# A decoder block on one core: gathering, two norms, a recurrence and the projections merged into one stage, with three maximum banks

**Trace summary.** The page is one execution under the profiler, slowest core; times in us unless marked ns, Lnnn a source line. Parts: engine busy times, 40 slices in busy tenths (PEclk is TensorE's granted clock), DMA queues, the critical chain, the costliest instruction groups (busy, mean ns, idle before and its releaser), DMA issues. The chain is left out here.

```text
span 1853.7 us, 28810 instructions
## 1 busy us (share of the span) xinstructions
PE 1449.3 (78%) x9654; PEld 858.1 (46%) x9655; DVE 933.8 (50%) x2098; ACT 534.8 (29%) x909; POOL 275.5 (15%) x228
## 2 busy tenths in 40 slices
PE   7597978699960399999613474898989969999997
PEld 4376756355550278777512440233333324444444
DVE  2445554243337345545567945675747225636353
ACT  2022332322224233334311020153535532212221
POOL 0000000000047423331262300000000000000000
PEclk9598988899965599999855785698989989999999
DMA  4904120102137344442340029205050031000000
GB/s 150 181 36 47 23 25 1 46 12 78 47 114 260 126 136 145 145 142 75 119 131 0 1 55 141 79 1 58 1 58 1 1 135 50 12 0 11 0 11 11
DMA packets 68090, 123.60 MB, mean 67 GB/s; under 512 B 8413, under 2 KB 52390, under 8 KB 66854
## 3 DMA queue, kind: packets, MB, share of 16 engines
q1 hardware_dynamic: 59174, 108.83, 23.8%
q0 software_dynamic: 3072, 8.39, 1.3%
q10 hardware_dynamic: 5760, 5.25, 0.8%
HBM read 85.41 MB, written 36.70 MB: 66 GB/s over the span
## 5 line engine op out<-in xcount | busy, mean ns | idle before, releaser
L2057 DVE CUSTOM_DVE_ANT_0 c_masked<-c_bank,c_mask_q 128x512 f32<-128x512 f32 x256 | 172.6, 690 | 81.3 <-PE c_bank L1934 76.7
L2033 ACT ACTIVATE c_probs<-c_pair 128x1024 f32<-128x1024 f32 x128 | 128.8, 1023 | 136.0 <-PE c_pair L1963 136.0
L1934 PE MATMUL c_bank<-c_ks,c_qs 65*128 65x512 f16 x256 | 113.9, 448 | 33.9 <-PEq L47 20.1
L1346 PE MATMUL e_h<-e_xh,m_wh 128*128 128x128 f16 x640 | 128.8, 225 | 0.0
L1346 PE MATMUL e_h<-e_xl,m_wh 128*128 128x128 f16 x640 | 126.3, 221 | 0.0
L1346 PE MATMUL e_h<-e_xh,m_wl 128*128 128x128 f16 x640 | 126.2, 221 | 0.0
L2259 DVE CAST f_high<-f_hf 128x512 bf16<-128x512 f32 x96 | 44.4, 463 | 144.8 <-ACT f_hf L2240 143.7
L1398 ACT ACTIVATE e_hf<-e_h,e_b_in 128x128 f32<-128x128 f32 x320 | 91.3, 369 | 75.2 <-PE e_h L1346 75.1
L645 DVE TENSOR_REDUCE a_mx<-a_bank 128x4 f16<-128x512 f32 (+2 forms) x192 | 82.3, 466 | 59.8 <-PE a_bank L491 57.6
L1962 PE MATMUL c_pair<-c_mask_k,ident 128*128 128x512 f16 x256 | 100.9, 394 | 11.9 <-DMA c_ks<-k_parts 10.3
L1357 PE MATMUL e_y<-m_wh,e_hh 128*128 x320 | 89.8, 281 | 20.0 <-issue 15.4
(11 more groups left out here) (370 smaller groups left out, 3032.1 us busy)
## 6 DMA issues: line engine op xcount, KB each, us to landing
g_raw<-in_moe_w SPq DMA_DIRECT2D x32, 512.0 KB, 4.9
e_raw<-in_ffn_w SPq DMA_DIRECT2D x32, 352.0 KB, 3.3
ffn_high<-e_raw_high SPq DMA_DIRECT2D x32, 176.0 KB, 1.9
ffn_low<-e_raw_low SPq DMA_DIRECT2D x32, 176.0 KB, 2.0
f_wl<-ffn_low SPq DMA_DIRECT2D x1, 5632.0 KB, 22.6
x_slots<-x_zeros SPq DMA_DIRECT2D x1, 5120.0 KB, 17.1
e_xt<-x_slots SPq DMA_DIRECT2D x40, 128.0 KB, 2.0
y_slots<-e_y ACTq DMA_DIRECT2D x40, 128.0 KB, 3.4
```

The lines of the kernel that those rows point to most:

```text
L1346: last = pe.matmul(hb[half * GROUPS + g][:, n * P:(n + 1) * P], weights(ws, base + (c * HID + hc * P), P), xs[:, half, c * P:(c + 1) * P], ...
L1934: pe.matmul(banks[u % 2][:, :], stacks.q[0:MAX_ROW, half, h, t * P:(t + 1) * P], stacks.kk[0:MAX_ROW, half, h, :], start=True, stop=True). ...
L2033: act.activation(probs[:, n % 2, 2 * (p % 2):2 * (p % 2) + 2, :], pair[p % 2][:, :, :], ACT.Exp).then_inc(exp_done.sem, 1)
L2057: dve.tensor_tensor_reduce(masked[:, u % 2, :], banks[u % 2][:, :], mask_q[:, t, :], 1.0, MASKED, ALU.add, ALU.max, mx[:, t, h:h + 1]).the ...
```

**Old kernel.**

| | us |
|---|---|
| median of three executions (1851.5 to 1858.41) | 1857.38 |
| the profiled execution | 1855.7 |
| its span in the trace | 1853.7 |
| PE / DVE / ACT / POOL busy in the span | 1449.3 / 933.8 / 534.8 / 275.5 |
| from the end of the experts to the first masked maximum | 915 to 1136 |

**Reference program.**

```python
x = _layernorm(x + mixture(x))            # per token: the sum of two experts' rows, weighted
x = _layernorm(x + recurrence(x))         # y = Re(conv(filter, x) + last_conv * phazor^(t+1)) * gate
Q = split_heads(x @ W_q + b_q)            # 16 heads of 16
K = split_heads(ctx @ W_k + b_k)
V = split_heads(ctx @ W_v + b_v)
scores = jnp.where(mask == 0, -1e9, Q @ K^T / sqrt(16))
x = _layernorm(x + softmax(scores) @ V @ W_o + b_o)
```

**Change tried.** Three stages (`gather_and_norm`, `recurrence`, the second `split_projection`) become one, `settle_and_project`, in which all engines go through the batches in one interleaved order: N is the first norm of a batch, R the second, K and Q the projections. The norms are applied in place by ScalarE, as scale and shift. The mask's conversion moves to the start of `two_way_attention`; its result goes through DRAM. The first stack of Q and K is loaded inside the new stage. In the masked attention the maxima use three PSUM banks instead of two, and the scores three single banks instead of two pairs, with one exponential per 512 columns instead of one per 1024.

```diff
+class MaskReady:
...
+    def vector(self, dve):
+        dve.memset(self.ones16[:, :], 1.0).then_inc(self.ones_set, 1)
+        dve.wait_ge(self.loaded, 16)
+        dve.tensor_scalar(self.seen[:, :, :], self.mask[:, 1, :, :], 0.0, None, ALU.not_equal).then_inc(self.ready, 1)
+        for n in range(2):
+            dve.tensor_scalar(self.added[:, n, :, :], self.mask[:, n, :, :], 0.0, MASKED, ALU.is_equal, ALU.mult).then_inc(self.finished, 1)
...
+    def vector_end(self, dve):
+        dve.wait_ge(self.counted, 1)
+        dve.tensor_scalar(self.q_scale[:, :], self.bank[:, :], 1.0, DH ** -0.5, ALU.min, ALU.mult).then_inc(self.finished, 1)
...
+def two_way_attention(nc, k, w, x_slots, ready_dram):
...
             sp.dma_start(b_s[:, :], w["xa_bs"]).then_inc(weights, 16)
+            ready.sync(sp)
...
+            ready.sync_end(sp)
             sp.wait_ge(zeroed, 16)
...
             scores(0, True)
+            ready.tensor(pe)
...
             scores_left(0)
+            ready.vector(dve)
+            ready.vector_end(dve)
...
-def gather_and_norm(nc, k, w, m, y_slots, rot, cross, mask, halves):
...
-def recurrence(nc, k, rot, cross, mask):
...
-def cross_attention(nc, k, w, q_dram, k_dram, cross, halves, late):
...
+class Settled:
...
+    def vector_add(self, dve, i, t, y):
+        dve.tensor_tensor(self.tile(i, t), y, self.tile(i, t), ALU.add).then_inc(self.summed.sem, 1)
+        dve.wait_ge(self.summed.sem, self.summed.at(i, t + 1))
+        dve.bn_stats(self.stats[:, t, :], self.tile(i, t)).then_inc(self.described.sem, 1)
...
+    def pool(self, pool, i):
+        pool.wait_ge(self.var_ready.sem, self.var_ready.at(i, 2))
+        pool.tensor_tensor(self.rstd[:, i, :], self.var_eps[:, i, :], self.k["minus_half"][:, 0:TILES],
+                           ALU.pow).then_inc(self.rstd_ready.sem, 1)
+        pool.wait_ge(self.rstd_ready.sem, self.rstd_ready.at(i, 1))
+        pool.tensor_tensor(self.shift[:, i, :], self.neg_mean[:, i, :], self.rstd[:, i, :], ALU.mult).then_inc(self.shift_ready.sem, 1)
+    def scalar(self, act, i):
+        act.wait_ge(self.shift_ready.sem, self.shift_ready.at(i, 1))
+        for t in range(TILES):
+            act.activation(self.tile(i, t), self.tile(i, t), ACT.Identity, bias=self.shift[:, i, t:t + 1],
+                           scale=self.rstd[:, i, t:t + 1]).then_inc(self.normed.sem, 1)
+GOT = 3
+TURNED = ("N0", "N1", "R0", "N2", "R1", "N3", "R2", "R3")
+PROJECTED = ("K0", "K1", "K2", "Q0", "K3", "Q1", "Q2", "Q3")
+def settle_and_project(nc, k, w, m, y_slots, stacks, masks, ready_dram, halves, q_dram, k_dram):
...
+            stacks.set_edges(sp, k["edges"], 0)
+            store("K0")
+            load_ctx(2)
+            store("K1")
+            load_ctx(3)
+            store("K2")
+            store("Q0")
+            store("K3")
+            sp.wait_ge(stored[0].sem, stored[0].at(0, 16 * 2 * KD))
+            sp.wait_ge(stored[1].sem, stored[1].at(1, 16 * 2 * KD))
+            stacks.load(sp, 0, 0)
+            for name in ("Q1", "Q2", "Q3"):
+                store(name)
...
+            def gather(i):
+                if i >= GOT:
+                    pool.wait_ge(combined.sem, combined.at(i - GOT, CHOICES * TILES))
+                for t in range(TILES):
+                    for n in range(CHOICES):
+                        pool.indirect_dma_start(got[:, i % GOT, t, n, :], None, y_slots,
+                                                bass.IndirectOffsetOnAxis(ap=m["slot"][:, n, i * TILES + t:i * TILES + t + 1], axis=0)
+                                                ).then_inc(gathered[i], 16)
             def rotate(i):
+                pool.wait_ge(xT_ready.sem, xT_ready.at(TURNED.index(f"N{i}"), KD))
+                if i >= 2:
+                    pool.wait_ge(out_ready.sem, out_ready.at(i - 2, 2))
                 for c in range(KD):
                     for n in range(2):
+                        last = pool.tensor_tensor(turning[:, i % 2, n, c, 0:SEQ], k["xT"][:, c, batch_cols(i)], rot.wave[:, n, c, 0:SEQ], ALU.mult)
                     last.then_inc(u_ready.sem, 1)
+            rot.pool(pool)
+            for i in range(GOT):
+                gather(i)
+            for name in TURNED:
+                i = int(name[1])
+                if name[0] == "N":
+                    settled.pool(pool, i)
+                    if i == 0:
+                        pool.wait_ge(rot.tables_ready, 1)
+                    rotate(i)
+                    if i == 0:
+                        gather(GOT)
+                else:
+                    recurred.pool(pool, i)
...
+            def sums(i):
+                pe.wait_ge(m_ready.sem, m_ready.at(i, KD))
+                if i >= 1:
+                    pe.wait_ge(recurred.summed.sem, recurred.summed.at(i - 1, TILES))
                 for t in range(TILES):
                     tok = slice(t * P, (t + 1) * P)
                     for c in range(KD):
+                        for n, part in enumerate((turning[:, i % 2, 0, c, tok], turning[:, i % 2, 1, c, tok], rot.wave_c[:, c, tok])):
+                            last = pe.matmul(half_of(sum_bank, t)[:, c * P:(c + 1) * P], part, k["ident"][:, :], start=(n == 0), stop=(n == 2))
+                    if t % 2 == 1:
+                        last.then_inc(out_ready.sem, 1)
...
+            biases(0)
+            pe.wait_ge(k_loaded, 32)
+            pe.wait_ge(comb_kept.sem, comb_kept.at(B - 1, 1))
+            project("K0")
+            biases(1)
+            turn_x("N0", settled)
+            project("K1")
+            sums(0)
+            turn_x("N1", settled)
+            biases(2)
+            turn_x("R0", recurred)
+            sums(1)
+            turn_x("N2", settled)
+            project("K2")
+            pe.wait_ge(q_loaded, 32)
+            project("Q0")
+            biases(3)
+            turn_x("R1", recurred)
+            sums(2)
+            turn_x("N3", settled)
+            project("K3")
+            project("Q1")
+            turn_x("R2", recurred)
+            sums(3)
+            project("Q2")
+            turn_x("R3", recurred)
+            project("Q3")
...
+            def take(i):
+                dve.wait_ge(gathered[i], 16 * CHOICES * TILES)
+                for n in range(CHOICES):
+                    if n >= 1:
+                        dve.wait_ge(combined.sem, combined.at(i, n * TILES))
+                    for t in range(TILES):
+                        dve.scalar_tensor_tensor(settled.tile(i, t), got[:, i % GOT, t, n, :], m["share"][:, n, i * TILES + t:i * TILES + t + 1],
+                                                 settled.tile(i, t), ALU.mult, ALU.add).then_inc(combined.sem, 1)
+                dve.wait_ge(combined.sem, combined.at(i, CHOICES * TILES))
+                dve.wait_ge(bias_done.sem, bias_done.at(i, 1))
+                for t in range(TILES):
+                    settled.vector_add(dve, i, t, half_of(bias_bank, t))
+                settled.vector_describe(dve, i)
+            def recur(i):
                 for c in range(KD):
                     dve.wait_ge(u_ready.sem, u_ready.at(i, c + 1))
                     for n in range(2):
+                        part = turning[:, i % 2, n, c, 0:SEQ]
+                        last = dve.tensor_tensor_scan(part, rot.rr[:, c, :], part, 0.0, ALU.mult, ALU.add)
                     last.then_inc(scanned.sem, 1)
                     dve.wait_ge(scanned.sem, scanned.at(i, c + 1))
+                    for n, wave in enumerate((rot.wave_a, rot.wave_b)):
+                        part = turning[:, i % 2, n, c, 0:SEQ]
+                        last = dve.tensor_tensor(part, part, wave[:, c, :], ALU.mult)
+                    last.then_inc(m_ready.sem, 1)
+            def add(i):
+                dve.wait_ge(settled.normed.sem, settled.normed.at(i, TILES))
                 for t in range(TILES):
+                    dve.wait_ge(out_ready.sem, out_ready.at(i, t // 2 + 1))
+                    recurred.vector_add(dve, i, t, half_of(sum_bank, t))
+                recurred.vector_describe(dve, i)
...
+            rot.vector(dve, chain)
+            chain.settle()
+            dve.sem_inc(rot.tables_ready, 1)
+            take(0)
+            dve.wait_ge(k_loaded, 32)
+            low("K0")
+            take(1)
+            low("K1")
+            recur(0)
+            take(2)
+            add(0)
+            recur(1)
+            low("K2")
+            add(1)
+            dve.wait_ge(q_loaded, 32)
+            low("Q0")
+            take(3)
+            recur(2)
+            low("K3")
+            add(2)
+            low("Q1")
+            recur(3)
+            add(3)
+            low("Q2")
+            low("Q3")
...
+def masked_attention(nc, k, w, stacks, mask_q, mask_k, halves):
...
-        banks = [ctx.enter_context(nc.psum_tensor(f"c_bank{n}", [P, SEQ], F32)) for n in range(2)]
-        pair = [ctx.enter_context(nc.psum_tensor(f"c_pair{n}", [P, 2, SEQ], F32)) for n in range(2)]
```

(182 more changed lines are left out.)

372 lines of the change are left out of this document (151 added, 221 removed).

**After the run.** Faster: a run takes 2.9% less time than it did.

The changed kernel took 1800.33 us (median of four, 1798.66 to 1807.56), and the kernel before, run beside it, 1856.52 us (median of four). The ratio is 0.9709, with a 95% interval of 0.9676 to 0.9742: faster by 56 us. The profiled spans differ by 57.3 us (1853.7 and 1796.4).

The account below looks back on a forecast made before the run. It held that waiting at seams, with no engine full, fills much of the 221 us before the first masked maximum. Stage -40, bank -8, mask +14, exponentials +2 gave -32: 1825 us, 8 times in 10 between 1797 and 1850.

Parts of the forecast that it names:

- The stage: Experts to first masked maximum: merging three stages into one takes about 180 us instead of 221, minus 40 us.
- the work that stays on VectorE: In the merged stage: about 116 us, after losing mask work (about 7 us) and normalizing (an estimated 18 us).
- The two seams it named: VectorE's waits before the change: 14.8 us behind the first pow, 18.5 us between last projection and first maximum.
- the engines' batch-by-batch order: Merged stage: each batch followed through gather, norm, rotation, scan, sums, norm and projection, giving about 180 us instead of 221.
- the second seam: Between the last projection and the first masked maximum: VectorE stands 18.5 us in the kernel before.
- the first seam that the prediction named: At the first pow: VectorE stands 14.8 us, because GpSimd reaches it only after all 32 gathers.
- The way to the other side: Merged stage: serial chaining for each norm removes its gain, exponentials stall TensorE; about 1870 us; slower by over 0.5%: 0.06.
- The third maximum bank: First 64 maxima of the masked attention: three banks remove a wait at every second one, a gain of about 8 us.
- The 0.24 us wait: Masked attention: VectorE's wait at every second one of the first 64 maxima, taken away by three banks, about 8 us.
- the later maxima gain little: Masked attention after the first 64 maxima: these run beside a nearly full TensorE, so little gain; no size given.
- The mask at the start of two-way attention: Mask load and conversion there: 7 us of VectorE and an estimated 7 us of waiting, together 14 us lost.
- Exponentials on single banks: Masked attention: exponentials on single banks instead of pairs cost an estimated 2 us.

**Why the prediction was right in direction and too small in size.**

It forecast 1825 us within 1797 to 1850; 1800.33 was measured. It forecast a gain of 32 us, and 56 came. The time lies 3 us inside the range's lower end, and that it does is partly luck: every term that was sized erred to the same side, and only a stage that nobody forecast lost 5.2 us of it again.

**The main cause.** The largest piece of the gain that a run isolated is the load of the first batch's keys and queries, 2 MB, which now runs beside the recurrence of the last batch: in those 25 us the DMA engines are 0.97 busy while VectorE works for 18.1 and TensorE for 15.4. Before, it started only 11.7 us ahead of the end of the last projections, with the sixteen stores of the last two batches behind it, and 19.5 us followed with next to no work on any engine and the DMA engines 0.96 busy. With the merged stage in the old order, the stage took 197.4 us; with only the first projections, their stores and the load moved forward, 178.4: 19.0 us. With the kernel after and only that load moved behind the last stores, it took 18.3 us more. The second piece, hardly smaller, is the third maximum bank: with two banks alone put back the kernel took 1817.65 us instead of 1800.33, 17.3 us more.

**The stage, forecast from 221 to 180 us, measured from 221.7 to 174.0.** The end was nearly right, and so was the work that stays on VectorE (116 forecast, 113.0 measured). The two seams it named, 14.8 us behind the first pow and 18.5 us ahead of the first maximum, did go (VectorE no longer waits for that pow, and 3.4 us remain ahead of the maximum). The step that failed is its reason: it let the engines' batch-by-batch order carry the term and had no term for the load under the second seam. Apart from the load and the work that goes with it, the interleaving brought 4.4 us (178.4 to 174.0), or 5.1 where the load was late in both orders (197.4 to 192.3). That 40 us were forecast and 47.7 came is therefore no proof of the reason given. The norms on ScalarE brought 7.2 us in the old order and 10.2 in the new one, by runs that gave them back to VectorE. That makes 19.0 + 4.4 + 7.2 = 30.6 of the 47.7. The other 17.1 came with merging the stages and moving the mask; no run split them, and what made them stays open. The traces show there VectorE's waits for GpSimd ahead of the first norms, 18.2 us before and 6.9 with the merged stage in the old order and the norms on VectorE, as the first pow then stands behind 24 gathers instead of 32: the first seam that the prediction named. They also show 7.3 us of mask conversion that VectorE no longer does, waits for ScalarE's transposes of 6.3 and 5.1 us that are gone, and the barrier ahead of the recurrence, 3.0 us. These add up to more than 17.1, so not all of each counts.

The way to the other side, that one fixed order would chain the engines until the stage lasted as long as the three had, for about 1870 us, did not come: even in the old order the merged stage was shorter (197.4 us).

**The third maximum bank, forecast 8 us, measured 17.3.** Mis-sized twice. The 0.24 us wait was read as the price of every second maximum. But maxima that follow one another overlap: each is 0.69 us long, and they start 0.61 us apart. The wait also undoes that overlap, and two maxima take 1.55 us instead of 1.22; 32 times 0.33 us is 10.6, and 10.4 was measured. And that the later maxima gain little was wrong: the masked attention's four batches (the turns) went from 324.1 to 317.2 us, and putting two banks back returned them to 324.0. Which wait in the turns this was, the traces don't tell: TensorE's waits for maxima there were 2.9 us before and 1.6 after.

**The mask at the start of two-way attention, forecast 14 us against, measured about 6.** Two-way attention's last weight step began at 518.7 instead of 512.3 us, 6.4 later. The experts ended 2.5 later in this trace, and 2.5 to 10.1 later over the seven changed kernels, whose code up to there is the same, with a median of 6.0; so this trace is at the lucky end. The load was awaited for 4.39 us, not 7, and the conversions were quicker there. Timeline of VectorE in the changed kernel:

```profile
368.36 1.23 DVE L816 TENSOR_SCALAR k_seen<-k_mask 128x2048 f16<-128x2048 int32 x1 [4.39 <-DMA k_mask<-in_mask]
369.50 2.35 DVE L818 TENSOR_SCALAR k_added<-k_mask 128x2048 f16<-128x2048 int32 x2
```

In the kernel before, the first took 2.19 us and the two others, not three, 2.11 each; here the three cost 3.6 us instead of the 7 that were charged.

**Exponentials on single banks, forecast 2 us against, measured 0.** With them and two maximum banks, the turns took 324.0 us, and 324.1 in the kernel before.

**Not in the forecast:** the feed-forward stage, which the diff doesn't touch, took 347.1 us instead of 341.9, and 345.8 to 347.4 in all seven changed kernels. The reason was not tried and stays open.

By terms, in the profiled spans: the stage 7.7 us better than forecast, the bank 9.3, the mask 11.5 (2.5 in this pair of profiles, not 14), the exponentials 2.0, the feed-forward 5.2 worse; together 25.3, and the forecast -32 becomes the -57.3 between the two spans.

**What to carry to other kernels.**

Where all engines stand still at the end of a stage, look at the DMA share of that window first: a large load that waits only for the first part of the results can start as soon as that part is stored, and here the work beside it was worth 19.0 us, the engines' finer order 4.4. Place it where no engine soon needs the buffers of the stores that follow, since those land behind it (after 16.7 us instead of 1.8 here). Price a wait in a chain of equal instructions by the distance between their starts, not by the wait that the profile prints: a wait of 0.24 us cost 0.33 here, and one more bank took it away at every second instruction.

**What the runs showed of the hardware.**

The same instruction on VectorE has two prices, by what GpSimd does meanwhile. Timeline of both engines, in the run with the old order and the norms on VectorE:

```profile
1042.10 4.74 POOL L1815 TENSOR_TENSOR n_turning<-xT,r_wave 128x512 f32<-128x512 f32 x4
1042.18 4.81 DVE L1707 TENSOR_SCALAR x<-x,r_rstd,r_shift 128x256 f32<-128x256 f32 x4 [1.40 <-POOL r_shift L1702]
...
1059.39 1.38 DVE L1707 TENSOR_SCALAR x<-x,r_rstd,r_shift 128x256 f32<-128x256 f32 x4 [1.41 <-POOL r_shift L1702]
```

Four tiles are normalized in 1.38 us, and in 4.81 us where GpSimd's four rotations run at the same time and end with them. Of the eight such groups in this run, the three beside rotations took 4.79 to 4.81 us and the other five 1.38 to 1.54. So what VectorE is spared by handing its norms to ScalarE depends on what stands beside them. The Trainium skill, page "GPSIMD Engine Reference", section "Specifications", says that GpSimd's SBUF interfaces are shared with VectorE, whose instructions contend for them in a 2-port performance mode or with two SBUF inputs; the 4.81 us beside GpSimd and 1.38 without agree with such a contention, and which of the two cases it is these rows don't show.
